# W2's Hadamard matmuls and the last layer norm in one block

### What does this kernel compute?

```python
def _L1_ffn_ref(x, W1, W2, W3):      # D = 512, H = 2048
    up_gate = jnp.einsum('bsd,hd->bsh', x, W1)
    up_lin = jnp.einsum('bsd,hd->bsh', x, W3)
    hidden = jax.nn.silu(up_gate) * up_lin
    hidden = fwht(hidden)            # normalized Walsh-Hadamard transform over the 2048
    return jnp.einsum('bsh,dh->bsd', hidden, W2)

x = x + ga * _L1_attn_ref(h, ...)
h = _layernorm(x, axis=-1) * (1 + cb) + sb
x = x + gb * _L1_ffn_ref(h, L1_ffn_W1, L1_ffn_W2, L1_ffn_W3)
```

### What was edited?

The matmuls on W2 and the layer norm go into one block. TensorE issues a group of transposes ahead of the matmuls 5, 8, 11 and 14; the matmuls have four of the PSUM banks and the transposes the other four. ScalarE takes 6 of the 16 copies and 13 of the 16 scaled evictions, VectorE the rest. The results are written over W2 in `nat`, the tile `wd` is gone. The two up-weights of the first two sets are loaded at the start of the block, and their down-weights once the block of W2 in question has been stored; `feed_forward` waits for the other six stores where it first writes over them.

```diff
--- before.py
+++ after.py
@@ -1820,8 +1820,12 @@
             dst = to.rearrange("p (k m) -> p k m", k=KC) if which < 2 else to.rearrange("p (m d) -> p m d", d=D)
             nc.sync.dma_start(dst, src).then_inc(self.s_w[slot], 16)
 
-
-def feed_forward(nc, ctx, t, sem, psum, h, h_lo, h_hi, x, bufs, sources, layer, name, at0, d_gates=None):
+    def load_down(self, nc, slot, src):
+        dst = self.raw[slot][:, 2, :].rearrange("p (m d) -> p m d", d=D)
+        nc.sync.dma_start(dst, src).then_inc(self.s_w[slot], 16)
+
+
+def feed_forward(nc, ctx, t, sem, psum, h, h_lo, h_hi, x, bufs, sources, layer, name, at0, s_kept, d_gates=None):
 
 
 
@@ -1881,6 +1885,7 @@
                         sp.wait_ge(s_down, chunk(i, GR * jj, 0))
                         bufs.load(nc, 1 - jj, sources(2 * i + jj + 1))
 
+            sp.wait_ge(s_kept, 16 * (NB - 2))
             loop(nc.sync, body)
 
         @block.tensor
@@ -1964,6 +1969,8 @@
             for T in range(GR):
                 if T == 1:
                     weights(0, 0, 2)
+                if T == 1:
+                    act.wait_ge(s_kept, 16 * (NB - 2))
                 nc.scalar.activation(h_hi[:, T, :, :], h[:, T, :, :], ACT.Copy).then_inc(s_hh, 1)
             loop(nc.scalar, body)
 
@@ -2046,42 +2053,141 @@
 
 
 
-def ffn_weights(nc, ctx, t, sem, psum, wd, nat, s_nat, store):
-
-    s_had, s_hev, s_dev, s_st = (sem(f"fw_{n}") for n in ("had", "hev", "dev", "stored"))
-    NBL = F // (2 * P)
+def ffn_weights_and_norm(nc, t, sem, psum, nat, s_nat, store, x, h, tmp, bufs, hidden_block):
+
+    NBL, GR = F // (2 * P), NT // 4
+    HAD, TURN = psum[0:4], psum[4:8]
+    AHEAD_OF = (5, 8, 11, 14)
+    ACT_HAS = (0, 2, 4, 6, 9, 12)
+    BY_ACT = (4, 4, 3, 2)
+    xn = [t.at(f"fw_xn{i}", [P, 4, D], F32, tmp + 8 * i) for i in range(2)]
+    mv = t.at("fw_mv", [P, NT, 2], F32, tmp + 16)
+    std = t.at("fw_std", [P, NT], F32, tmp + 16.25)
+    (s_had, s_hev, s_dev, s_chain, s_var, s_std, s_xn, s_tr, s_aev, s_vev) = (
+        sem(f"fw_{n}") for n in ("had", "hev", "dev", "chain", "var", "std", "xn", "tr", "aev", "vev"))
+    s_st = [sem(f"fw_stored{j}") for j in range(3)]
+    LAYER, HALF = 1, 1
+
+    def wait_turned(eng, c):
+
+        if c in ACT_HAS:
+            eng.wait_ge(s_hev, ACT_HAS.index(c) + 1)
+        else:
+            eng.wait_ge(s_dev, c + 1 - sum(a < c for a in ACT_HAS))
+
+    def scaled(g, k):
+        at = k * B + g // NH
+        return h[:, g, k, :], TURN[k][:, :], t.mod[:, LAYER, 2 * HALF + 1, at:at + 1], t.mod[:, LAYER, 2 * HALF, at:at + 1]
 
     with nc.Block() as block:
         @block.sync
         def _(sp):
+            for j in range(2):
+                bufs.load(nc, j, hidden_block(j)[0:2])
             for j in range(NBL):
-                sp.wait_ge(s_hev, j + 1)
-                sp.wait_ge(s_dev, j + 1)
-                sp.dma_start(store[j, :, :, :], wd[:, 2 * j:2 * j + 2, :]).then_inc(s_st, 16)
+                for c in (2 * j, 2 * j + 1):
+                    wait_turned(sp, c)
+                sp.dma_start(store[j, :, :, :], nat[:, 2 * j:2 * j + 2, :]).then_inc(s_st[min(j, 2)], 16)
+                if j in (3, 4):
+                    sp.wait_ge(s_st[j - 3], 16)
+                    bufs.load_down(nc, j - 3, hidden_block(j - 3)[2])
 
         @block.tensor
         def _(pe):
+            def turned(c):
+                pe.wait_ge(s_nat, 16 * 4)
+                if c >= 4:
+                    wait_turned(pe, c - 4)
+                nc.tensor.matmul(HAD[c % 4][:, :], t.had, nat[:, c, :], start=True, stop=True).then_inc(s_had, 1)
+
+            def turn(g):
+                pe.wait_ge(s_xn, g + 1)
+                if g:
+                    pe.wait_ge(s_aev, sum(BY_ACT[0:g]))
+                    if KC * g > sum(BY_ACT[0:g]):
+                        pe.wait_ge(s_vev, KC * g - sum(BY_ACT[0:g]))
+                for k in range(KC):
+                    for i in range(4):
+                        mm = nc.tensor.transpose(TURN[k][:, i * P:(i + 1) * P], xn[g % 2][:, i, k * P:(k + 1) * P], t.ident)
+                mm.then_inc(s_tr, 1)
+
             for c in range(FC):
-                pe.wait_ge(s_nat, 16 * 4)
-                if c >= 8:
-                    pe.wait_ge(s_dev if c % 2 else s_hev, c // 2 - 3)
-                nc.tensor.matmul(psum[c % 8][:, :], t.had, nat[:, c, :], start=True, stop=True).then_inc(s_had, 1)
+                if c in AHEAD_OF:
+                    turn(AHEAD_OF.index(c))
+                turned(c)
 
         @block.scalar
         def _(act):
-            for c in range(0, FC, 2):
+            def had(c):
                 act.wait_ge(s_had, c + 1)
-                nc.scalar.activation(wd[:, c, :], psum[c % 8][:, :], ACT.Copy).then_inc(s_hev, 1)
+                nc.scalar.activation(nat[:, c, :], HAD[c % 4][:, :], ACT.Copy).then_inc(s_hev, 1)
+
+            def norm(g):
+                act.wait_ge(s_tr, g + 1)
+                for k in range(BY_ACT[g]):
+                    to, bank, scale, bias = scaled(g, k)
+                    nc.scalar.activation(to, bank, ACT.Identity, scale=scale, bias=bias).then_inc(s_aev, 1)
+
+            had(0)
+            act.wait_ge(s_var, 1)
+            nc.scalar.activation(std[:, :], std[:, :], ACT.Sqrt).then_inc(s_std, 1)
+            had(2)
+            had(4)
+            norm(0)
+            had(6)
+            norm(1)
+            had(9)
+            norm(2)
+            had(12)
+            norm(3)
 
         @block.vector
         def _(dve):
-            for c in range(1, FC, 2):
+            link = chained(dve, s_chain)
+
+            def had(c):
                 dve.wait_ge(s_had, c + 1)
-                nc.vector.tensor_copy(wd[:, c, :], psum[c % 8][:, :]).then_inc(s_dev, 1)
-
-    def stored():
-        nc.sync.wait_ge(s_st, 16 * NBL)
-    return stored
+                nc.vector.tensor_copy(nat[:, c, :], HAD[c % 4][:, :]).then_inc(s_dev, 1)
+
+            def rows(g):
+                if g >= 2:
+                    dve.wait_ge(s_tr, g - 1)
+                for i in range(4):
+                    n = 4 * g + i
+                    ins = nc.vector.tensor_scalar(xn[g % 2][:, i, :], x[:, n, :], mv[:, n, 0:1], std[:, n:n + 1],
+                                                  ALU.subtract, ALU.mult)
+                ins.then_inc(s_xn, 1)
+
+            def norm(g):
+                dve.wait_ge(s_tr, g + 1)
+                for k in range(BY_ACT[g], KC):
+                    to, bank, scale, bias = scaled(g, k)
+                    nc.vector.tensor_scalar(to, bank, scale, bias, ALU.mult, ALU.add).then_inc(s_vev, 1)
+
+            for i in range(NT):
+                ins = nc.vector.bn_aggr(mv[:, i, :], t.stats[:, i, :])
+            link(ins)
+            nc.vector.tensor_scalar(std[:, :], mv[:, :, 1], EPS, None, ALU.add).then_inc(s_var, 1)
+            had(1)
+            dve.wait_ge(s_std, 1)
+            link(nc.vector.reciprocal(std[:, :], std[:, :]))
+            rows(0)
+            had(3)
+            rows(1)
+            had(5)
+            rows(2)
+            had(7)
+            had(8)
+            rows(3)
+            had(10)
+            had(11)
+            norm(2)
+            had(13)
+            norm(3)
+            had(14)
+            had(15)
+
+    return s_st[2]
 
 
 
@@ -2212,10 +2318,8 @@
                 sp.dma_start(nat[:, 4 * j:4 * j + 4, :], d_turned[:, 4 * j:4 * j + 4, :]).then_inc(s_nat, 16)
 
         output_projection(nc, ctx, t, sem, psum, o_lo, o_hi, ld, 1, "op1", load_w2)
-        wd = region("ffn_wd", 96, [P, FC, D])
         blocks = [d["L1_ffn_W1"], d["L1_ffn_W3"],
                   nc.dram_tensor("ffn_down", [F // (2 * P), P, 2, D], F32, kind="Internal").ap()]
-        stored = ffn_weights(nc, ctx, t, sem, psum, wd, nat, s_nat, blocks[2])
         h = region("h_l1b", 0, [P, NT // 4, KC, QC])
         h_lo, h_hi = (at(f"h_l1b_{n}", [P, NT // 4, KC, QC], FR, kib) for n, kib in (("lo", 0), ("hi", 64)))
         bufs = FeedForwardBuffers(t, sem, "ffn", 96)
@@ -2223,13 +2327,8 @@
         def hidden_block(j):
             return [w[j, :, :, :] for w in blocks]
 
-        def first_blocks():
-            stored()
-            for j in range(2):
-                bufs.load(nc, j, hidden_block(j))
-
-        layer_norm(nc, ctx, t, sem, psum, x, h, 1, 1, "ln1b", tmp=64, stats_done=True, prefetch=first_blocks)
-        feed_forward(nc, ctx, t, sem, psum, h, h_lo, h_hi, x, bufs, hidden_block, 1, "ffn", 144)
+        s_kept = ffn_weights_and_norm(nc, t, sem, psum, nat, s_nat, blocks[2], x, h, 144, bufs, hidden_block)
+        feed_forward(nc, ctx, t, sem, psum, h, h_lo, h_hi, x, bufs, hidden_block, 1, "ffn", 144, s_kept)
         finish(x)
```

### Where does the old version spend its time?

One profiled execution on the slowest core, in us unless ns is written; L12 is line 12 of the kernel. 1 busy time (PEld: TensorE's weight loads), 2 busy tenths in 40 slices (PEclk: granted clock), 3 DMA queues, 4 the chain that ended last, 5 costly groups with the idle time before them and its releaser, 6 DMA issues. The chain is left out here.

```text
span 2109.7 us, 26141 instructions
## 1 busy us (share of the span) xinstructions
PE 1884.6 (89%) x8776; PEld 1321.5 (63%) x8776; DVE 1146.3 (54%) x2599; ACT 797.5 (38%) x1524; POOL 484.9 (23%) x624
## 2 busy tenths in 40 slices
PE   6987999999856999669979999998969999999996
PEld 4564555554745777437855555554648888888885
DVE  5565666665674545355336666664754444444443
ACT  2244666666071555241005666665051111221110
POOL 0002234433402333100002344342501111111110
PEclk8987999999986999889988999999989999999998
DMA  7104344443562666860022434344230000000002
GB/s 288 54 1 92 75 106 102 94 104 81 180 244 90 210 209 205 316 259 30 1 50 49 110 84 107 90 94 143 110 134 0 30 31 30 30 0 30 30 1 80
DMA packets 72621, 209.75 MB, mean 99 GB/s; under 512 B 19120, under 2 KB 19760, under 8 KB 67632
## 3 DMA queue, kind: packets, MB, share of 16 engines
q1 hardware_dynamic: 66256, 187.71, 29.1%
q0 software_dynamic: 6240, 20.45, 2.9%
HBM read 113.48 MB, written 35.65 MB: 71 GB/s over the span
## 5 line engine op out<-in xcount | busy, mean ns | idle before, releaser
L1040 ACT ACTIVATE at_pt<-bank 128x512 f32<-128x512 f32 (+3 forms) x768 | 323.3, 496 | 210.2 <-PE bank L969 209.9
L1076 DVE CUSTOM_DVE_ANT_0 bank<-bank,neg_row 128x128 f32<-128x128 f32 (+3 forms) x512 | 241.7, 515 | 222.4 <-PE bank L934 222.4
L959 PE MATMUL bank<-at_pt,at_ve 128*64 128x512 f32 (+3 forms) x1536 | 292.4, 502 | 0.0
L969 PE MATMUL bank<-at_qs,at_ks 128*128 128x512 f32 (+3 forms) x768 | 266.8, 387 | 28.6 <-ACT at_pt L1040 26.1
L934 PE MATMUL bank<-at_ks,at_qs 96*128 96x512 f32 (+3 forms) x768 | 242.5, 373 | 37.3 <-DMA at_ks<-at_kh 34.2
L969 PEld LDWEIGHTS bank<-at_qs,at_ks 128*128 128x128 f32 x768 | 139.2, 191 | 172.8 <-issue 75.2
L869 POOL TENSOR_SCALAR_AFFINE_SELECT at_pt<-at_pt 128x256 f32<-128x256 f32 x256 | 110.3, 431 | 459.3 <-ACT at_pt L1040 457.3
L1902 PE MATMUL bank<-h_l1b_hi,ffn_whi 128*128 128x512 f32 x512 | 200.1, 391 | 9.8 <-DVE h_l1b_lo L2030 9.8
L1902 PE MATMUL bank<-h_l1b_lo,ffn_whi 128*128 128x512 f32 x512 | 199.9, 390 | 0.0
L1902 PE MATMUL bank<-h_l1b_hi,ffn_wlo 128*128 128x512 f32 x512 | 199.7, 390 | 0.0
L2042 POOL TENSOR_TENSOR ffn_hidlo<-ffn_hid,ffn_hidhi 128x512 fp32r<-128x512 f32 x64 | 82.6, 1290 | 485.4 <-ACT ffn_hidhi L1951 485.4
(11 more groups left out here) (315 smaller groups left out, 3304.5 us busy)
## 6 DMA issues: line engine op xcount, KB each, us to landing
moe_wo<-in_L_ffn_wo SPq DMA_DIRECT2D x39, 512.0 KB, 4.1
at_qs<-at_qh SPq DMA_DIRECT2D x128, 128.0 KB, 2.3
at_ks<-at_kh SPq DMA_DIRECT2D x128, 128.0 KB, 2.4
wmod<-in_L_wmod SPq DMA_DIRECT2D x12, 1024.0 KB, 11.2
at_ks<-at_kl SPq DMA_DIRECT2D x64, 128.0 KB, 2.4
at_qs<-at_ql SPq DMA_DIRECT2D x64, 128.0 KB, 2.4
k_l<-inverse SPq DMA_DIRECT2D x64, 128.0 KB, 2.8
moe_wi<-in_L_ffn_wi SPq DMA_DIRECT2D x8, 1024.0 KB, 7.9
```

The lines of the kernel that those rows point to most:

```text
L959: mm = nc.tensor.matmul(POD[64 * a:64 * a + 64, at:QC], ve[p][:, tb, a, :], pt[s % PTS][:, a, at:QC], start=(tb == 0), stop=(tb == 4 * c + 3))
L969: nc.tensor.matmul(PS2[u % 3][:, at:QC], ks[p][:, a, tb * P:(tb + 1) * P], qs[p][:, a, c * QC + at:(c + 1) * QC], start=True, stop=True).t ...
L1040: nc.scalar.activation(pt[s % PTS][:, a, at:QC], PS2[u % 3][:, at:QC], ACT.Exp).then_inc(s_exp, 1)
L1076: nc.vector.tensor_tensor_reduce(out=here, in0=here, in1=t.neg_row[:, QC - n:QC], scale=-1.0, scalar=3e38, op0=ALU.add, op1=ALU.min, accum ...
```

### How fast was the old version?

| what | value |
| --- | --- |
| time, median of 3 runs | 2113.78 us (2108.98 to 2114.08) |
| profiled execution: time, span | 2111.42 us, 2109.7 us |
| TensorE, VectorE, ScalarE busy, share of the span | 89%, 54%, 38% |
| 1521.5 to 1541.5 us: TensorE busy, granted clock | 16.99 us, 0.83 |
| 1541.5 to 1545 us: TensorE busy | 0.00 us |
| 1545 to 1569 us: TensorE busy, granted clock | 11.58 us, 0.71 |
| store of a block of W2, issue to landing, median | 2.6 us |

### What happened to the run time?

About level: a run takes 0.48% less time than it did.

The changed kernel takes 2102.11 us (median of 9 runs, 2097.86 to 2108.37), the kernel before 2113.78 us (median of 9, 2108.18 to 2116.96). The ratio is 0.9952, 95% interval 0.9941 to 0.9963: 10.1 us less, with 7.8 to 12.5 us inside the interval. The two medians by themselves lie 11.67 us apart; the ratio and its interval are what is used from here on.

The account below looks back on a forecast made before the run. TensorE was taken to bound the shared block, 24.8 us of work plus about 1 us of waits, and the kernel afterwards. The next block starts near 1551 instead of 1560.70 us, gaining 9.7 us: 2103.0 us, range 2099.0 to 2107.5 us.

Parts of the forecast that it names:

- TensorE as the limit of the shared block: Shared Hadamard and norm block: TensorE's 24.8 us of work exceeds ScalarE's about 14 us and VectorE's about 19 us.
- waits for banks: Shared block: later groups of transposes wait for the four shared banks, together about 1 us.
- Start of the next block: Feed-forward block: forecast to start near 1551 us, where it started at 1560.70 us.
- The 6.3 us of splitting up to the first matmul: Start of the feed-forward block: the 6.3 us of splitting before its first matmul were forecast to stay.
- What is saved survives to the end: After the first feed-forward matmul: TensorE bounds the kernel, so time saved before it should survive to the end.
- its gain of 9.7 us: Whole kernel: forecast saving of 9.7 us, a microsecond more or less by how well the waits mesh.
- The early loads: Feed-forward start: weights are loaded early; the wait for stores comes after about 5 us of ScalarE work, when they have landed.
- The strongest way to slower, 2121 us: Shared block: lower clock throughout turns 24.8 us into about 43 us, kernel 2121 us; chance of over 0.3% slower 0.03.

### Why was the prediction right, and which terms were off?

**Main cause.** The kernel became 10.1 us faster (ratio 0.9952, 0.9941 to 0.9963) because VectorE and ScalarE now prepare the last layer norm while TensorE still does the Hadamard matmuls of W2. The stretch from the first Hadamard matmul to the first feed-forward matmul fell from 43.55 to 32.68 us. About 0.8 us of these 10.87 us come from a shorter time at TensorE's lower clock over the first Hadamard matmuls (4.5 us instead of 6.1 us), which varies by nearly as much between traces where the code up to there is the same; the other 10.1 us are what the change did. More than half is the head of the norm (aggregation, square root with its table load, first normalised rows): in one block with all matmuls first, the stretch was 33.72 us with the head during the matmuls and 39.41 us with the head behind them, 5.69 us apart. Those 5.69 us are a wait of 4.55 us on TensorE and transposes at the lower clock behind that wait (two groups in 5.38 us instead of 3.66 us), less about 0.6 us elsewhere, most of it a shorter wait ahead of the third group of transposes (0.69 us instead of 1.22 us). Giving 3 of the 16 scaled evictions to VectorE brought 2.39 us in the old two blocks, going to one block 1.75 us, and placing the transposes among the matmuls 1.04 us; with equal time at the lower clock it is 1.7, 1.5 and 1.0 us, and 5.9 us for the head.

**TensorE as the limit of the shared block: right.** The forecast summed 24.8 us of matmuls and transposes and about 1 us of waits for banks. TensorE took 24.5 us from first to last, with 0.8 us of waits. ScalarE was forecast at 14 us and VectorE at 19 us, though its terms add up to nearer 18; the rows give 14.2 and 18.3 us.

**Start of the next block: a microsecond off.** It was forecast 27.6 us after the first Hadamard matmul, and came 26.4 us after it (1549.21 - 1522.81). The forecast took the 16.99 us of Hadamard matmuls over from the kernel before; 0.8 us of that was the longer time at the lower clock. The waits for banks were 0.8 us instead of 1 us. The 6.3 us of splitting up to the first matmul stayed, 6.28 us.

**What is saved survives to the end: held as far as the traces can tell, but the clock was left out of the sum.** From the first to the last feed-forward matmul the changed kernel took 526.02 us instead of 524.87 us, so in this pair of traces 10.87 us became 9.7 us. Within 0.1 us the difference is the clock's: the first feed-forward matmuls ran at a granted clock of 0.50 (the lower of the two levels, 1.2 GHz) for 6.0 us instead of 3.5 us. The forecast had no term for this, nor for the 0.8 us gained at the first Hadamard matmuls, and the two went against each other; that its gain of 9.7 us is met so exactly is luck. Whether the change causes the 1.15 us is not shown. Three other kernels (the old two blocks with shared evictions, one block with all matmuls first, and the same with the head of the norm behind them) had the same 8.14 us of idle time ahead of the feed-forward and ran 4.6, 5.0 and 5.7 us at the lower clock, and there is one trace for each. A forecast of 2103.0 us, range 2099.0 to 2107.5 us, met 2102.11 us.

**The early loads: named without a size.** They have landed before they are needed, as forecast. What the forecast did not say is that the whole gain hangs on it. With the loads put back behind the landing of all stores, the shared block still ended early, but ScalarE waited 11.24 us for weights, the stretch was 42.10 us and the kernel no faster than before (ratio 1.0013, 1.0002 to 1.0024). With the loads early but the two blocks kept, the stretch was 43.15 us and the ratio 0.9994 (0.9978 to 1.0011). Neither half is worth much alone. The trace of the late loads would make that kernel about 1.2 us faster than before, its timed interval says 0.4 to 5.1 us slower; this difference isn't explained. In the other experiments the trace agrees with the timed interval within 0.1 us.

**The strongest way to slower, 2121 us, because the mix of transposes and waits keeps TensorE at its lower clock: it did not happen.** The granted clock was 1.00 from 1531 to 1547 us in the changed kernel, with groups of transposes and waits of 0.39 us among the matmuls. The Trainium skill, "TensorE: Matmul & The Clock Gate", Part 4 on PE-mode transposes, says that the full clock doesn't engage for transposes, from measurements in bf16. The traces here, in fp32, don't agree: in the kernel before, behind 5.5 us of idle time, the clock rose from 0.50 to 1.00 while TensorE did nothing but transposes, as its windows show below. At full clock a group of 16 took 1.94 us in the mixed order and with all matmuls first alike.

**The table load.** The square root's table load took 1.28 us in every run; in the changed kernel it runs while TensorE goes on with its first matmuls. It was no cost of its own in the kernel before either: it ended at 1543.23 us, and the square root waited for VectorE's side of the head (aggregation and the addition behind it) until 1543.35 us. What TensorE waited for was the chain on VectorE. The Trainium skill, "ScalarE: Activation LUTs", section "What ACT_TABLE_LOAD costs", gives about 1283 ns for the load, and the trace agrees. It adds about 1380 ns of drain to each switch of tables, and this doesn't show here: in the changed kernel ScalarE's copy ended at 1525.49 us, the load ran from 1525.50 to 1526.78 us, and the square root began at 1526.80 us.

### What carries over to other kernels?

When a block that is bound by TensorE is followed by one whose first matmul waits for other engines, look first for the head of the second that depends on nothing in the first, and start it there; the fine interleaving on TensorE came last, with a tenth of the gain. Before a stretch is shortened, check the slack of every transfer that it hides: loads that nobody waited for before made ScalarE wait 11.24 us once the stretch was shorter. Before a step of a microsecond is read from one pair of traces, compare how long TensorE ran at its lower clock behind each wait: here that alone moved the same matmuls by up to a microsecond.

### What did the hardware show beyond that?

The clock rose while TensorE did nothing but transposes. The windows of the kernel before, over its first two groups of transposes (window and its length, then PE, PEld, DVE, ACT, POOL busy, granted clock, DMA share, GB/s):

```profile
1541.50:1545.90 4.40, 0.00 (x1) 0.00 (x1) 3.57 (x23) 1.50 (x2) 0.00 (x0) 0.69 0.57 193
...
1547.00:1548.00 1.00, 1.00 (x7) 1.00 (x6) 0.67 (x2) 0.00 (x0) 0.00 (x0) 0.50 1.07 365
1548.00:1549.00 1.00, 1.00 (x7) 1.00 (x6) 0.00 (x0) 0.00 (x0) 0.00 (x0) 0.50 0.90 328
...
1550.00:1551.00 1.00, 1.00 (x11) 1.00 (x11) 1.00 (x4) 1.00 (x3) 0.00 (x0) 1.00 1.03 369
```

TensorE had idled 5.5 us, did nothing but transposes from 1545.90 us, at 0.50 up to 1550 us and at 1.00 from there. The first two groups took 5.68 us there and 5.36 to 5.47 us in three experiments with a wait of 4.55 to 5.50 us ahead of them, against 3.66 us without one. A wait ahead of TensorE's work thus cost 1.7 to 2.0 us more than the wait itself.

Half of the time at the lower clock is what it costs, and that explains nearly all of the scatter between kernels. Over all eight kernels of this case the time from the first to the last feed-forward matmul, the same work each time, lay between 524.67 and 526.10 us, and the time at the lower clock at its start between 3.0 and 6.1 us; with half of the second taken off the first, between 523.0 and 523.2 us are left. How long the lower clock lasts does not follow the length of the idle time ahead: 17.3 us of it were followed by 4.1 us at 0.50, 9.8 us by 3.0 and 3.5 us, 8.1 us by 4.6 to 6.0 us in four kernels, 7.8 us by 6.1 us. At the first Hadamard matmuls, behind the same code and the same 5.03 us of idle time in all eight, it lasted from 4.2 to 6.1 us. What sets it stays open.
